# Gated cross-attention and FP4 feed-forward: x and the weight units turned by DMA instead of TensorE, the norm's statistics moved from VectorE to ScalarE

### What does this kernel compute?

```
x   : [2, 2048, 512] f32;  ctx : [2, 77, 512];  mask : [2, 77]
# 1. gated cross-attention, 16 heads of 32
q = layernorm(x) @ Wq * 32**-0.5;  k = ctx @ Wk;  v = ctx @ Wv
attn = softmax(q @ k.T + mask term);  x = x + tanh(g_xattn) * (attn @ v) @ Wo
# 2. gated feed-forward, inner width 1408
fp4_linear(a, w): both operands quantised in blocks of 16 to the FP4 grid
                  (scale = max|block| / 6), dequantised, then a @ w.T
z = layernorm(x);  h = silu(fp4_linear(z, w_gate)) * fp4_linear(z, w_up)
x = x + tanh(g_ffn) * fp4_linear(h, w_down)
```

### What does the change do?

- In the loop TensorE no longer transposes x (tiles 2 and on) or the weight units (all but two at the end). ScalarE and VectorE split the untransposed rows into high and low f16 halves in SBUF (`x_h`, `x_l`, `w_h`, `w_l`), and the sync engine's queue turns each half into its place by a transposing DMA, four a step.
- VectorE's `bn_stats` and `bn_aggr` are replaced by two ScalarE passes with an accumulator (a copy that sums, a square that sums) and two more one-column operations on GpSimd.
- On GpSimd the norm's small operations leave the head of the step and follow the rounding; they are for tile t+3 instead of t+2. ScalarE applies the norm at the head of the next step.
- The x loads run one tile further ahead; `keep` and `hide` lie in E; two PSUM slots a step fewer are taken in turn.

```diff
 # sync queue
+            def turn_weight(u):
+                sp.wait_ge(wT_hi, u + 1)
+                sp.dma_start_transpose(by_chunk(Fh[:, u * D:(u + 1) * D]), w_h).then_inc(w_turned, 16)
+                sp.wait_ge(wT_lo, u + 1)
+                sp.dma_start_transpose(by_chunk(Fl[:, u * D:(u + 1) * D]), w_l).then_inc(w_turned, 16)
+            def turn_x(t):
+                sp.wait_ge(q_ps, t)
+                sp.wait_ge(xT_hi, t + 1)
+                sp.dma_start_transpose(by_chunk(xTh[:]), x_h).then_inc(x_turned, 16)
+                sp.wait_ge(xT_lo, t + 1)
+                sp.dma_start_transpose(by_chunk(xTl[:]), x_l).then_inc(x_turned, 16)
+            for t in range(TILES):
+                if t + 3 < TILES:
+                    load(t + 3)
...
+                turn_weight(t)
+                if 0 < t < TILES - 2:
+                    turn_x(t + 2)
 # gpsimd
+            def row_mean(t, a):
+                pool.wait_ge(x_summed, t - 1)
+                nc.gpsimd.tensor_tensor(neg_mean[:, a, :], x_sum[:, a, :], K["minus_share"][:], ALU.mult).then_inc(negated, 1)
+            def row_rstd(t, a):
+                pool.wait_ge(squares_summed, t - 1)
+                nc.gpsimd.tensor_tensor(var[:, a, :], square_sum[:, a, :], K["share"][:], ALU.mult).then_inc(var_done, 1)
...              # var_eps, rstd (pow), shift, as before
             def step(t, a, j):
-                if not isinstance(t, int) or t + 2 <= TILES:
-                    ln_rstd(t + 2, a)
                 weight_divide(t + 1, 1 - a)
                 pool.wait_ge(w_abs_done, t + 2)
                 if past(t, 2):
                     residual(t - 2)
-                weight_round(t + 1, 1 - a)
+                weight_round(t + 1, 1 - a, t + 3 if norm else None)   # row_mean(t + 3) inside
+                if norm:
+                    row_rstd(t + 3, 1 - a)
 # scalar
+            def row_sum(t, a, j):
...
+                act.wait_ge(xT_lo, t - 1)
+                nc.scalar.activation(xn[:, a, :], tile(t), ACT.Copy, accum_out=x_sum[:, a, :]).then_inc(x_summed, 1)
+            def row_square(t, a):
+                act.wait_ge(negated, t + 1)
+                nc.scalar.activation(squares[:], xn[:, a, :], ACT.Square, bias=neg_mean[:, a, :],
+                                     accum_out=square_sum[:, a, :]).then_inc(squares_summed, 1)
+            def x_row_high(t, a):
+                act.wait_ge(xn_done, t + 1)
+                if not is_tile(t, 2):
+                    act.wait_ge(x_turned, TURNED * (t - 2))
+                nc.scalar.activation(x_h, xn[:, a, :], ACT.Copy, scale=X_SCALE).then_inc(xT_hi, 1)
+            def weight_high(u):
+                act.wait_ge(w_q_done, u + 1)
+                if not is_tile(u, 0):
+                    act.wait_ge(w_turned, TURNED * u)
+                nc.scalar.activation(w_h, w_q[:], ACT.Copy).then_inc(wT_hi, 1)
 # scalar, the step (t > 0)
-                    weight_high(t, slot(a, W_JOB))
-                    exp(t, 0)
-                    weight_abs(t + 1)
-                    ln_apply(t + 2, a)
+                    weight_high(t)
+                    row_apply(t + 2, a)
+                    x_row_high(t + 2, a)
+                    weight_abs(t + 1)
+                    exp(t, 0)
+                    row_sum(t + 3, 1 - a, j + 1 + a)
                     q_high(t + 1, 1 - a, slot(a, Q_JOB))
                     o_high(t - 1, slot(a, OT_JOB))
-                x_high(t + 2, slot(a, X_JOB))
                 p_high(t, 0)
+                    row_square(t + 3, 1 - a)
                 exp(t, 1)
                 gate(t - 1, slot(a, WO_JOB))
                 p_high(t, 1)
 # vector
+            def x_row_low(t, a):
...
+                nc.vector.scalar_tensor_tensor(out=x_l, in0=xn[:, a, :], scalar=X_SCALE, in1=x_h,
+                                               op0=ALU.mult, op1=ALU.subtract).then_inc(xT_lo, 1)
-                nc.vector.tensor_tensor(job_dst(u, Fl, K["zTl"]), ring[r][:], job_dst(u, Fh, K["zTh"]),
-                                        ALU.subtract).then_inc(wT_lo, 1)
+                nc.vector.tensor_tensor(w_l, w_q[:], w_h, ALU.subtract).then_inc(wT_lo, 1)
 # vector, the step
-                    ln_stats(t + 2, a, j + 1)
-                    ln_moments(t + 2, a)
...
+                        x_row_low(t + 2, a)      # ahead of q_low; x_low stood after softmax_max(t, 1)
 # tensor, the step (t > 0)
                 score(t, a, 0, b)
-                pe.wait_ge(xT_lo, t + 2)
-                    weight_transpose(t, slot(a, W_JOB))
-                        pe.wait_ge(gated_done, t - 1)
+                    pe.wait_ge(x_turned, TURNED * t)
                 project_q(slot(a, Q_JOB), range(0, GROUPS // 2))
                     values(t - 1, 1, b_before)
                 project_q(slot(a, Q_JOB), range(GROUPS // 2, GROUPS))
-                    pe.wait_ge(wT_lo, t + 1)
+                        pe.wait_ge(gated_done, t - 1)
                     o_transpose(t - 1, slot(a, OT_JOB))
                 score(t, a, 1, b)
-                    pe.wait_ge(q_lo, t + 2)
-                    x_transpose(t + 2, a, slot(a, X_JOB))
                 p_transpose(t, 0)
+                    pe.wait_ge(q_lo, t + 2)
                     project_o(t - 1, slot(a, WO_JOB))
                 p_transpose(t, 1)
                 values(t, 0, b)
```

More of the change, by code:

```diff
@@ L130, in slot @@
 def slot(parity, job):
-    return (5 * parity + job) % 2
-W_JOB, Q_JOB, OT_JOB, X_JOB, WO_JOB = range(5)
+    return (3 * parity + job) % 2
+Q_JOB, OT_JOB, WO_JOB = range(3)
+TURNED = 2 * 16
 def attention(nc, A, K, sem):
@@ L158, in attention @@
             ("stats", 6), ("moments", 2), ("var_eps", 1), ("neg_mean", 1), ("rstd", 1), ("shift", 1)))
-        xn = sb("xn", [P, 2, D])
+        x_sum, square_sum, var = (sb(n, [P, 2, 1]) for n in ("x_sum", "square_sum", "var"))
+        xn, squares = sb("xn", [P, 2, D]), sb("x_squares", [P, D], BF16)
         xTh, xTl = sb("xTh", [P, KC * P], F16), sb("xTl", [P, KC * P], F16)
+        (x_h, w_h), (x_l, w_l) = ((K[n][:, 0, :], K[n][:, 1, :]) for n in ("zTh", "zTl"))
         qTh, qTl = sb("qTh", [P, 2, GROUPS * P], F16), sb("qTl", [P, 2, GROUPS * P], F16)
@@ L164, in attention @@
         E = sb("E", [P, 2, PADDED])
+        keep, hide = (E[:, i, 0:BATCH * KEYS].rearrange("p (b k) -> p b k", b=BATCH) for i in range(2))
         PTh, PTl = sb("PTh", [P, 2, PADDED], F16), sb("PTl", [P, 2, PADDED], F16)
@@ L254, in _, with load_x @@
         def _(sp):
-            def load_x(j, a):
-                sp.dma_start(tile(2 * j + a), A["x"][bass.ds((2 * j + a) * P, P), :]).then_inc(x_in[a], 16)
+            def load_x(t, a):
+                sp.dma_start(tile(t), A["x"][bass.ds(t * P, P), :]).then_inc(x_in[a], 16)
             def load_unit(unit, a):
@@ L271, in _ @@
                 load_raw("q", at)
-            load_x(0, 1)
+            load_x(1, 1)
             load_unit(0, 0)
@@ L276, in _, with load, by_chunk @@
             load_raw("o")
[L280 to L291, removed]
+            sp.wait_ge(x_in[0], 16)
+            load_x(2, 0)
+            def load(t):
+                sp.wait_ge(w_x_done, t - 1)
+                sp.wait_ge(unit_in[t % 2], 16 * (t // 2))
+                load_unit(t, t % 2)
+                if t + 1 < TILES:
+                    sp.wait_ge(x_in[(t + 1) % 2], 16 * ((t + 1) // 2))
+                    load_x(t + 1, (t + 1) % 2)
+            def by_chunk(ap):
+                return ap.rearrange("p (c n) -> p c n", n=P)
+            def turn_weight(u):
[9 more added lines that the diff above has]
+                sp.dma_start_transpose(by_chunk(xTl[:]), x_l).then_inc(x_turned, 16)
+            load(2)
+            for t in range(TILES):
+                if t + 3 < TILES:
+                    load(t + 3)
+                if t == 0:
+                    turn_x(2)
+                turn_weight(t)
+                if 0 < t < TILES - 2:
+                    turn_x(t + 2)
+                if t == TILES - 3:
+                    sp.wait_ge(w_x_done, TILES)
+                    load_unit(LAST_UNIT, 1)
+            sp.wait_ge(w_turned, TURNED * TILES)
         @block.gpsimd
@@ L296, in _ @@
             nc.gpsimd.memset(K["neg_half"][:], -0.5).then_inc(eps_set, 1)
+            nc.gpsimd.memset(K["share"][:], 1.0 / D).then_inc(eps_set, 1)
+            nc.gpsimd.memset(K["minus_share"][:], -1.0 / D).then_inc(eps_set, 1)
             nc.gpsimd.memset(Kh[:], 0.0).then_inc(zeroed, 1)
@@ L312, in ln_rstd @@
                 nc.gpsimd.tensor_tensor(shift[:, a, :], neg_mean[:, a, :], rstd[:, a, :], ALU.mult).then_inc(shift_done, 1)
+            def row_mean(t, a):
[4 more added lines that the diff above has]
+                nc.gpsimd.tensor_tensor(var[:, a, :], square_sum[:, a, :], K["share"][:], ALU.mult).then_inc(var_done, 1)
+                pool.wait_ge(var_done, t - 1)
+                nc.gpsimd.tensor_tensor(var_eps[:, a, :], var[:, a, :], K["eps"][:], ALU.add).then_inc(eps_added, 1)
```

(126 more changed lines are left out.)

48 lines of the change are left out of this document (15 added, 33 removed).

### Where does the old version spend its time?

The page is one execution under the profiler, slowest core; times in us unless marked ns, Lnnn a source line. Parts: engine busy times, 40 slices in busy tenths (PEclk is TensorE's granted clock), DMA queues, the critical chain, the costliest instruction groups (busy, mean ns, idle before and its releaser), DMA issues.

```text
span 1110.4 us, 21818 instructions
## 1 busy us (share of the span) xinstructions
PE 1059.3 (95%) x7632; PEld 629.3 (57%) x7632; DVE 915.5 (82%) x1653; ACT 486.6 (44%) x837; POOL 456.0 (41%) x594
## 2 busy tenths in 40 slices
PE   3799999999999978899999999999999999999998
PEld 3777878787878743344444444444444444444444
DVE  6788888888888867888888878888888887888867
ACT  5456666666666634333333433333333343333221
POOL 4457676767676733223323322322332332233120
PEclk9899999999999999999999999999999999999999
DMA  6111111111111000322332232232223223223213
GB/s 207 40 41 55 40 54 41 53 42 55 49 45 42 25 1 19 62 64 45 62 63 54 45 71 64 45 71 64 45 60 63 57 45 71 64 45 71 64 37 81
DMA packets 144209, 61.68 MB, mean 56 GB/s; under 512 B 128283, under 2 KB 130587, under 8 KB 144181
## 3 DMA queue, kind: packets, MB, share of 16 engines
q1 hardware_dynamic: 143461, 61.22, 22.8%
q10 hardware_dynamic: 720, 0.09, 0.1%
HBM read 21.71 MB, written 8.39 MB: 27 GB/s over the span
## 4 chain that ended last, share of the span: by engine, by line
PE 59%; DVE 1%; ACT 1%; POOL 1%; issue 0%; DMA 0%; SPq 0%; ACTq 0%; POOLq 0%; DVEq 0%
PE down_ps L1527 20%; PE gate_ps L1504 19%; PE up_ps L1504 19%; PE late_ps L1544 1%; DMA hTl<-h_l 0%; DVE h_neg L1343 0%; ACT squares L1189 0%; ACT z L1195 0%; DVE z_x L1299 0%; DVE h_x L1337 0%; POOL f_rstd L1133 0%; ACT h_h L1224 0%; ACT row L1185 0%; DVE z_amax L1285 0%; SPq L1087 0%
## 5 line engine op out<-in xcount | busy, mean ns | idle before, releaser
L1146 POOL TENSOR_TENSOR h_q<-h_neg,h_nscale 128x768 f32<-128x768 f32 (+1 forms) x62 | 99.9, 1611 | 323.6 <-DVE h_neg L1343 323.6
L1504 PE MATMUL gate_ps<-Fh,zTh 128*128 128x512 f16 (+1 forms) x384 | 139.5, 363 | 3.5 <-ACT silu L1212 2.3
L1504 PE MATMUL up_ps<-Fh,zTh 128*128 128x512 f16 (+1 forms) x384 | 139.5, 363 | 2.3 <-DVE h L1320 2.3
L1504 PE MATMUL up_ps<-Fl,zTh 128*128 128x512 f16 (+1 forms) x384 | 139.5, 363 | 0.0
L1504 PE MATMUL gate_ps<-Fl,zTh 128*128 128x512 f16 (+1 forms) x384 | 139.4, 363 | 0.0
L1504 PE MATMUL up_ps<-Fh,zTl 128*128 128x512 f16 (+1 forms) x384 | 139.4, 363 | 0.0
L1504 PE MATMUL gate_ps<-Fh,zTl 128*128 128x512 f16 (+1 forms) x384 | 139.3, 363 | 0.0
L1320 DVE SCALAR_TENSOR_TENSOR h<-up_ps,silu 128x512 f32<-128x512 f32 (+1 forms) x96 | 62.0, 646 | 88.3 <-PE up_ps L1504 87.4
L1527 PE MATMUL down_ps<-Fh,hTh 128*128 128x512 f16 x341 | 129.9, 381 | 3.5 <-DMA hTl<-h_l 3.5
L1212 ACT ACTIVATE silu<-gate_ps 128x512 f32<-128x512 f32 (+1 forms) x96 | 53.5, 558 | 178.5 <-PE gate_ps L1504 178.4
L1527 PE MATMUL down_ps<-Fl,hTh 128*128 128x512 f16 x341 | 129.8, 381 | 0.0
(11 more groups left out here) (213 smaller groups left out, 2728.0 us busy)
## 6 DMA issues: line engine op xcount, KB each, us to landing
w_raw<-in_units SPq DMA_DIRECT2D x33, 256.0 KB, 2.8
X<-in_x SPq DMA_DIRECT2D x32, 256.0 KB, 2.7
out_x<-X SPq DMA_DIRECT2D x32, 256.0 KB, 2.3
X<-in_Wk SPq DMA_DIRECT2D x2, 512.0 KB, 8.3
X<-in_Wq SPq DMA_DIRECT2D x2, 512.0 KB, 9.6
X<-in_Wv SPq DMA_DIRECT2D x1, 1024.0 KB, 10.7
X<-in_Wo SPq DMA_DIRECT2D x1, 1024.0 KB, 11.0
hTh<-h_h SPq DMA_TRANSPOSE x34, 3.6
```

The costliest lines, as they stand in the source:

```text
L1146: nc.gpsimd.tensor_tensor(blocks(h_q[:, halves[i]]), blocks(h_neg[:, halves[i]]), block_scalars(h_nscale[:, half_blocks[i]], half_blocks[i ...
L1504: last = nc.tensor.matmul(dst[:, 0:width(c)].rearrange("p (u n) -> p u n", n=P), x[:, a, at], w[:, units + first:units + first + count, k, :],
```

### How long did it take before?

| | |
|---|---|
| time, median of 3 | 1111.01 us (1110.99 to 1111.08) |
| the profiled execution: its own time, its span | 1112.26 us, 1110.4 us |
| busy over the span | TensorE 1059.3 us, VectorE 915.5, ScalarE 486.6, GpSimd 456.0 |
| busy in the 100 us from 100 to 200 us (attention) | TensorE 97.69 us, VectorE 87.23, ScalarE 61.63, GpSimd 69.43 |
| busy in the 690 us from 420 to 1110 us (feed-forward) | TensorE 679.08 us, VectorE 566.13, ScalarE 241.51, GpSimd 191.67 |
| granted TensorE clock, 100 to 400 us | 1.00 |

### Faster or slower?

Faster: a run takes 1.8% less time than it did.

| | before | after |
|---|---|---|
| time, median | 1111.04 us (1110.99 to 1111.08, 4 runs) | 1091.62 us (1091.43 to 1092.95, 4 runs) |
| span of the profiled execution (its own time) | 1110.4 us (1112.26) | 1089.7 us (1091.52) |
| one attention step, 100 to 150 us | 11.08 us | 10.37 us |

The ratio is 0.9823, 95% interval 0.9812 to 0.9834: 19.4 us faster. A step is taken as the distance of ScalarE's gated copy to the one four steps on (before 100.36 and 144.69 us, after 105.33 and 146.79), divided by four. The 0.71 us a step, over the 27 to 29 steps that the change reaches in full, are 19 to 21 us, so the steps account for it.

A forecast was written before the change was run, and what follows sets the result against it. TensorE was taken to bound the attention stage; a step of about 10.4 us instead of 11.0 saves 0.6 x 29 = 17 us, giving 1093 us, between 1078 and 1109. Without collisions, 1.0 x 29 gives 1082 us.

The forecast's parts named there:

- TensorE bounds the stage, and a step falls from 11.0 to about 10.4 us: Attention stage: TensorE, busy 97.83 us of 100, sets the pace; 0.6 us a step over 29 steps saves 17 us.
- The change frees 1.0 us of TensorE a step: Attention step: transposes of the weight unit (0.6 us) and x (0.65), plus 0.25 us waiting, free 1.0 us, given overlap.
- Collisions of VectorE's two new low halves with GpSimd: Attention step: both read SBUF operands beside GpSimd; each meeting half of a 1.2 us loss puts VectorE at its old load.
- The loop of GpSimd and ScalarE: Attention step: divide, absolute value, residual, rounding, rstd, with the norm now ahead of ScalarE's absolute value; needs 9.7 to 10.4 us.
- VectorE loses the statistics: Attention step: VectorE sheds 0.68 us of statistics, set against its low halves now reading both operands from SBUF.
- The strongest way to a slower kernel: Both low halves wait out a whole GpSimd operation, lengthening the loop through ScalarE's absolute value: 11.4 us a step, 1122 us; slower 0.11.

### Why the prediction came out right, and where its terms were wrong

The main cause of the 19.4 us: TensorE set the pace of the attention stage, and the change took from its step 0.91 us of f32 transposes (eight of 128x128) and the 0.41 us for which it stood ahead of x's transposes until the query's low half was there. With eight dead transposes (of the identity, with a result that nobody reads) and that wait put back into the changed kernel, everything else left as changed, it took 1111.24 us, ratio 1.0001 to the kernel before. With the transposes alone it took 1100.34 us. So the transposes put back cost 8 us, and the wait on top of them another 11. The split belongs to that order: part of what comes first disappears in the waits that the changed kernel has, and the wait alone was not tried. The sum does not depend on it.

- *TensorE bounds the stage, and a step falls from 11.0 to about 10.4 us.* Right for the kernel before: 11.08 to 10.37 us, and 1091.62 us against 1093 predicted. After the change TensorE waits 0.60 us a step for ways over ScalarE and VectorE, so it no longer sets the pace alone.
- *The change frees 1.0 us of TensorE a step.* This term was too small: it was 1.32 us. The prediction read 1.25 us of transposes and 0.25 us of waiting, 1.5 us, and took 1.0 of it, because neighbouring instructions overlap. The transposes measured 0.91 us (0.43 for the weight unit, 0.48 for x), against the 0.75 that this leaves for them. The wait of 0.25 us is what is recorded between matmuls; from the end of the scores to the first transpose it was 0.41 us. A wait of TensorE is the distance between two starts less the known length of the first.
- *Collisions of VectorE's two new low halves with GpSimd, 0.6 us each, give 0.4 us back.* This step failed. 0.60 us a step was given back, and the collisions had no visible part in it. x's low half did meet GpSimd, and took 0.88 instead of 0.69 us; the weight unit's took 0.68 us, as before the change, and it was GpSimd's residual that grew, from 1.28 to 1.60 us. With x's low half cut to one column the kernel took 1091.57 us, no less than with it whole. What took time back were two waits that the transposes used to cover. The attention output's way over ScalarE and VectorE takes 2.13 us, and TensorE has 1.80 us of other work: 0.33 us. The way from the end of one output projection over ScalarE and VectorE's list to the normalised output takes 5.61 us, and TensorE has 5.34 us of work: 0.27 us. Eight dead transposes in the old places filled both waits. That these two ways are what makes them is read from the trace; no run shortened one.
- *The loop of GpSimd and ScalarE needs 9.7 to 10.4 us.* The terms of that sum were not given. The loop does not bind: with GpSimd's residual and x's low half both cut to one column, 1.5 us a step less for GpSimd, the kernel took 1094.65 us, not less. In the changed kernel's trace the norm's shift is ready at 210.35 us and ScalarE, going through its list, applies it at 210.65.
- *VectorE loses the statistics, 0.68 us a step, which helps to pay for the collisions.* They bought nothing. With the statistics back on VectorE the kernel took 1092.95 us, ratio 0.9827 against 0.9823: no part of the gain, and no cost.
- *The strongest way to a slower kernel was a low half that waits out a GpSimd operation, 1122 us.* It did not happen, but it was close, and by another way than ScalarE's absolute value. With GpSimd's residual cut to one column, GpSimd came 1.5 us earlier, its addition began just ahead of x's low half, that took 1.71 us, TensorE waited 0.70 us a step longer before the output projection, and the kernel took 1109.5 us. With x's low half cut to one column as well, the kernel took 1094.65 us. With x's low half moved behind the second softmax maximum it took 1.33 us there, and the kernel 1114.4 us. The gain thus rests on where that one operation stands.

The price came out right because two errors met: 0.32 us a step too little freed, 0.20 us too little given back. That they nearly cancel is luck, and what gave back was not what the prediction named.

In the kernel with both cuts a one-column operation of VectorE that began 0.11 us after GpSimd's addition ended 0.02 us after it, and with only the residual cut GpSimd's one-column mean took 0.64 instead of 0.19 us behind the long low half. This agrees with the Trainium skill, page "SBUF — State Buffer", section "Who interferes with whom", which says that a VectorE instruction with two SBUF inputs contends with a GpSimd one that reads SBUF, and calls the port pair that they share an exclusive lock.

With TensorE as the engine that bounds, eight f32 transposes a step put back cost 8 us of the kernel, while four transposing DMAs a step, with medians of 2.4 to 3.3 us from issue to landing, were never waited for in the loop. The Trainium skill, page "VectorE: DVE Perf Modes", section "Rules for kernel authors", advises TensorE for a 128x128 transpose where PSUM will do as destination; with that these runs agree only in part.

### What carries over to other kernels?

When work leaves the engine that bounds, look for what that work was covering: here 0.6 us of hand-overs came out of the shade of 0.9 us of transposes and 0.4 us of waiting. What a piece of work and the wait beside it are worth shows when both are put back together: here 8 us for the work alone, 19 us with the wait. Before a VectorE operand moves from PSUM to SBUF, find which GpSimd operation runs at that moment, and put the operation where none has just begun. Making an engine that does not bind faster cost 18 us here, because it then arrived at the wrong moment.

### What was unexpected of the hardware?

- The same VectorE instruction, 128x512 from two SBUF operands, took 0.88 us in the changed kernel, 1.33 with it moved behind the second softmax maximum, and 1.71 with GpSimd's residual cut. It began 0.34, 0.80 and 1.16 us before the GpSimd operation then running was over. In all three, and in every step from 150 to 300 us, it ended 0.53 to 0.56 us after that operation. In the changed kernel:

```profile
212.91 1.57 POOL L383 TENSOR_TENSOR X<-gated,X 128x512 f32 x1 [1.22 <-ACT w_abs L495]
...
214.14 0.89 DVE L714 SCALAR_TENSOR_TENSOR zTl<-xn,zTh 128x512 f16<-128x512 f32 x1
```

- With one operand in PSUM and one in SBUF it took 0.69 us in the kernel before, and GpSimd's subtraction, which began 0.15 us after it, took its usual 1.27 us:

```profile
219.68 0.69 DVE L618 SCALAR_TENSOR_TENSOR xTl<-ring,xTh 128x512 f16<-128x512 f32 x1
...
219.83 1.27 POOL L326 TENSOR_TENSOR w_x<-w_x,w_abs 128x512 f32<-128x512 f32 x1
```

- The time for which an instruction is blocked in this way is inside its own duration, not in the idle time before it, so no view of waits shows it. A mean duration that differs between kernels is the sign.
- In the attention loop transposing DMAs went from none to four a step, and the share of time in which the DMA engines are busy from 0.15 to 0.48, with no wait in the loop for the landing.
